# Dual attention, the block-scaled feed-forward and 32-head attention: three stages of a decoder kernel made one pipeline over 192 heads

## The chip, the cores and the metric

The kernel runs on one core of a Trainium2 chip. The metric is the device time of one execution in microseconds (us). PE is TensorE, DVE VectorE, ACT ScalarE, POOL GpSimd, SP the engine that issues DMAs.

## What is computed

The residual stream x has 4 batches of 256 tokens and 256 channels, in float32. Four layers follow each other, each with an attention-like part and a feed-forward part, eight sublayers in all. Only three of them matter here; each reads the layer norm of x over the channels and adds its result, times a gain, to x.

```python
# layer 2, attention: 16 heads of 16 channels; the last 16 of 256 context rows are "dca" rows
q = LN(x @ Wq + bq); k, v = heads(y_main @ Wkv + b); k = LN(k)      # LN over the 16 channels of a head
ctx = softmax(q k^T / 4) v + softmax(q k_dca^T / 4) v_dca
x = x + tanh(g) * (ctx @ Wo + bo)
# layer 2, feed-forward: every 32 channels share an exponent, elements are rounded to few bits
def _mx_linear(x, w): return einsum(quantise_activation(x), quantise_weight(w))
x = x + tanh(g) * _mx_linear(silu(_mx_linear(h, w_gate)) * _mx_linear(h, w_up), w_down)     # 256 -> 1024 -> 256
# layer 3, attention: 32 heads of 8 channels, 256 keys, rotary positions on q and k
x = x + tanh(g) * (softmax(rope(q) rope(k)^T / sqrt(8)) v @ Wout + bout)
```

A token's result depends on its own batch alone, and in the feed-forward on the token alone.

## The kernel before

The program holds x in SBUF as X (128 partitions, 8 tiles of 128 tokens) and runs eight sublayers one after another: `mamba`, `fq`, `rms`, `glu`, `dual`, `mx`, `rope`, `moe`, numbered 0 to 7. Each sublayer has one function per engine. Semaphores are set by hand, and the order of every engine is the order in which the code is written. Between two sublayers stands `sublayer_end`: every engine drains and waits for the other three compute engines. A sublayer begins with `stats_vector` and `stats_gpsimd` (a small chain over the statistics of all 8 tiles: DVE, then one power on POOL, then DVE).

`dual` (the attention of layer 2, 64 heads: 4 batches of 16) and `rope` (the attention of layer 3, 128 heads: 4 batches of 32) share the code of `narrow_heads`. It first prepares batch 0 in order: keys, values, x normalised and turned, queries, keys and queries turned into channel rows, keys masked by POOL. Then it loops over the heads n. PE computes the scores of two heads ahead (`score_pair`, L1597), turns the exponentials of head n with 4 transposes (`turn`, L1607), every fourth head multiplies by the values (`values`, L1621), every eighth turns the outputs back (L1631). DVE takes the maximum (L1898), copies the turned heads of even n (L1905) and divides (L1916, L1920). ACT takes the exponential (L1757) and copies the turned heads of odd n (L1765). The results of PE's transposes and small products go through a ring of three PSUM banks (4, 5, 7), in an order that `planned()` lists. The tables `AT2` and `AT3` say at which head of a batch each step of the next batch's preparation (k, v, xt, q, kt, qt) and of the previous batch's output (`oct`, `y`, then `update` on DVE, L1926 to L1933) stands.

`mx` (the feed-forward of layer 2) works on pairs of tiles: `inputs` quantises two tiles of normalised x (512 elements per partition), PE turns them (L2256) and multiplies by gate and up (L2265), ACT applies Silu (L2207), DVE multiplies (L2144) and quantises 1024 elements in `hidden` (L685 to L712), POOL rounds (L705, L707), PE turns (L2275) and multiplies by the down weights (L2280), DVE updates X (L2156). The weights, quantised earlier in `rms`, are turned by 48 transposes at the head of `mx` (L2247) and copied by DVE and ACT; before that POOL copied half of them to another place in `glu` (L1230).

## Time and profile before

| | |
|---|---|
| three runs | 1344.86, 1342.02, 1344.61 us; median 1344.61 |
| the profiled execution | 1343.89 us, its span 1342.2 us |
| PE busy | 1010.3 us (75%) |
| DVE busy | 907.4 us (68%) |
| ACT busy | 604.0 us (45%) |
| POOL busy | 288.4 us (21%) |
| mean granted TensorE clock | 0.872 of full speed |

A page of the profile gives for each engine the time in which it executed something, and the chain of work that ended last, followed back from the last instruction. The program is a row of stages, so that a share of the whole says little. The stages are looked at by windows, in us from the span's start: `glu` 633 to 712, `dual` 712 to 876, `mx` 876 to 1015, `rope` 1015 to 1257, `moe` to the end.

### The profile page before, as it was taken

What the parts mean: (1) busy time and instruction counts of PE and PEld (TensorE: products, weight loads), DVE (VectorE), ACT (ScalarE), POOL (GpSimd) and SP (SyncE); (2) the same over time, 40 slices, a digit from 0 to 9 for tenths busy, and PEclk for the clock granted to TensorE, in tenths of its full rate; (3) what the DMA queues carried; (4) which work ended last, traced back from release to release, by engine and by line L of the source; (5) the groups of instructions that cost most, each with busy time, mean ns of one, the idle gap of its engine ahead of it and who ended that gap; (6) DMA issues with size and microseconds to landing.
All of it is one profiled execution on the core that took longest, in us unless ns stands there. A gap on an engine that the chain in (4) does not pass through costs nothing.

```text
span 1342.2 us, 17914 instructions
## 1 busy us (share of the span) xinstructions
PE 1010.3 (75%) x5575; PEld 686.6 (51%) x5576; DVE 907.4 (68%) x1586; ACT 604.0 (45%) x1433; POOL 288.4 (21%) x219
## 2 busy tenths in 40 slices
PE   2636665448999999997996899832335999999597
PEld 0212222327888888886454666611113666666254
DVE  7699996766888888876234676667883667777411
ACT  2323331335656665664213666621112676677421
POOL 4037774001111111111103222012233012010000
PEclk7768888758999999999897999976666899999799
DMA  8300000400000000001000000000000000000000
GB/s 261 88 0 0 0 0 0 160 1 1 1 1 1 1 1 1 1 1 38 26 0 0 1 1 1 1 0 0 0 0 1 1 1 1 2 1 1 1 0 31
DMA packets 21712, 21.16 MB, mean 16 GB/s; under 512 B 7608, under 2 KB 17792, under 8 KB 21632
## 3 DMA queue, kind: packets, MB, share of 16 engines
q1 hardware_dynamic: 21632, 20.16, 4.9%
q8 instruction: 42, 0.69, 0.2%
q14 instruction: 38, 0.31, 0.1%
HBM read 19.10 MB, written 1.05 MB: 15 GB/s over the span
## 4 chain that ended last, share of the span: by engine, by line
PE 52%; DVE 17%; DVEq 12%; issue 7%; ACT 6%; POOLq 2%; POOL 2%; ACTq 1%
DVEq L491 6%; PE PS L1597 6%; PE PS L1607 6%; PE PS L924 3%; PE PS L904 3%; PE PS L1273 3%; PE PS L1621 3%; PE PS L934 3%; PE PS L886 3%; PE PS L2408 2%; PE PS L943 2%; PE PS L2415 2%; ACT WORK L1757 2%; PE PS L914 2%; PE PS L1280 2%
## 5 line engine op out<-in xcount | busy, mean ns | idle before, releaser
L1757 ACT ACTIVATE WORK<-PS,WORK 128x256 f32<-128x256 f32 (+1 forms) x384 | 157.8, 472 | 41.9 <-DVE WORK L1898 41.7
L1898 DVE TENSOR_REDUCE WORK<-PS 128x2 f32<-128x512 f32 (+1 forms) x192 | 121.2, 674 | 80.0 <-PE PS L1597 79.5
L1607 PE MATMUL PS<-ident,WORK 128*128 128x128 f32 x768 | 118.4, 288 | 13.3 <-ACT WORK L1757 12.5
L316 POOL TENSOR_TENSOR WORK<-WORK 128x1024 f32<-128x1024 f32 x32 | 103.6, 3258 | 82.3 <-DVE WORK L500 82.3
L355 PE MATMUL PS<-WORK,ident 128*128 128x512 f32 x128 | 78.8, 764 | 51.3 <-POOL WORK L316 51.3
L1607 PEld LDWEIGHTS PS<-ident,WORK 128*128 128x128 f32 x768 | 85.6, 144 | 53.6 <-issue 27.4
L1597 PE MATMUL PS<-WORK 32*128 32x256 f32 (+1 forms) x768 | 108.8, 413 | 1.4 <-POOL WORK L1451 1.0
L878 POOL TENSOR_TENSOR WORK<-WORK 128x256 f32<-128x256 f32 x64 | 45.6, 714 | 286.6 <-ACT WORK L993 286.2
L500 DVE TENSOR_TENSOR_SCAN WORK<-WORK 128x1024 f32<-128x1024 f32 x32 | 94.4, 2988 | 4.4 <-issue 4.4
L1597 PEld LDWEIGHTS PS<-WORK 32*128 32x128 f32 x768 | 66.6, 193 | 34.7 <-issue 20.1
L414 ACT ACTIVATE WORK<-WORK 128x1020 f32<-128x1020 f32 x32 | 36.6, 1146 | 99.7 <-DVE WORK L500 81.4
L355 PEld LDWEIGHTS PS<-WORK,ident 128*128 128x128 f32 x128 | 28.8, 241 | 96.3 <-POOL WORK L316 72.0
L1006 ACT ACTIVATE WORK<-PS,WORK 128x256 f32<-128x256 f32 x128 | 70.4, 553 | 10.0 <-DVE WORK L1084 10.0
L934 PE MATMUL PS<-ARENA,WORK 128*128 128x256 f32 x256 | 70.9, 399 | 0.5 <-ACT WORK L1015 0.5
L189 POOL TENSOR_TENSOR rstd<-st,mhalf 128x8 f32<-128x8 f32 x8 | 13.1, 1643 | 265.7 <-DVE st L181 265.7
L924 PE MATMUL PS<-WORK 128*128 128x256 f32 x256 | 67.3, 386 | 2.8 <-DVE WORK L1090 2.8
L1905 DVE COPY WORK<-PS 128x512 f32<-128x512 f32 x96 | 65.4, 682 | 2.6 <-PE PS L1607 2.6
L886 PE MATMUL PS<-XT,ARENA 128*128 128x256 f32 x256 | 66.5, 384 | 0.6 <-ACT WORK L999 0.6
L904 PE MATMUL PS<-WORK 128*128 128x256 f32 x256 | 65.8, 380 | 0.0
L1765 ACT ACTIVATE WORK<-PS 128x512 f32<-128x512 f32 x96 | 57.5, 599 | 8.0 <-PE PS L1607 7.7
L1080 DVE TENSOR_REDUCE WORK<-PS 128x2 f32<-128x512 f32 x64 | 44.1, 689 | 23.0 <-PE PS L904 22.3
L924 PEld LDWEIGHTS PS<-WORK 128*128 128x128 f32 x256 | 47.4, 192 | 23.6 <-issue 13.5
(296 smaller groups left out, 2094.9 us busy)
## 6 DMA issues: line engine op xcount, KB each, us to landing
ARENA<-in_L_qkv SPq DMA_DIRECT2D x1, 4096.0 KB, 16.7
ARENA<-in_L_wo SPq DMA_DIRECT2D x1, 2048.0 KB, 22.3
ARENA<-in_L_w SPq DMA_DIRECT2D x2, 1024.0 KB, 6.3
X<-in_x SPq DMA_DIRECT2D x1, 1024.0 KB, 6.0
WORK<-in_L_gate SPq DMA_DIRECT2D x1, 1024.0 KB, 5.8
WORK<-in_L_up SPq DMA_DIRECT2D x1, 1024.0 KB, 8.4
WORK<-in_L_down SPq DMA_DIRECT2D x1, 1024.0 KB, 10.3
out<-X SPq DMA_DIRECT2D x1, 1024.0 KB, 4.4
```

The source lines that it names most:

```text
L316: nc.gpsimd.tensor_tensor(m_hc[:, g, :], m_h2[s][:, g, :], m_cs[:, s, :], ALU.mult).then_inc(hc_ready, 1)
L355: last = nc.tensor.matmul(PS[:, 4 + HALF * g + k, :], ident[:, :], m_hc[:, g, k * BANK:(k + 1) * BANK], start=False, stop=False, skip_grou ...
L491: dve.drain()
L500: nc.vector.tensor_tensor_scan(m_h2[s][:, g, :], m_da[:, g, :], m_dbu[:, g, :], 0.0, ALU.mult, ALU.add).then_inc(da_free, 1)
L886: last = nc.tensor.matmul(PS[:, query_bank(n), 0:S], w_qkv[:, h, k * P:(k + 1) * P], XT[:, k, b * S:(b + 1) * S], start=k == 0, stop=k == 1)
L904: last = nc.tensor.matmul(PS[:, n % 2, l * S:(l + 1) * S], r_q[:, n % 3, l * P:(l + 1) * P], r_knt[:, n // GH % 3, n % GH, :], start=True, ...
L924: last = nc.tensor.matmul(PS[:, 3, 0:S], r_ctx[:, LT * b + k, :], r_pt[:, n % 2, k, :], start=k == 0, stop=k == LT - 1)
L934: last = nc.tensor.matmul(PS[:, 4, l * D:(l + 1) * D], r_ut[:, n % 2, l * P:(l + 1) * P], w_om[:, h, :], start=h == 0 and l == 0, stop=h = ...
L1597: last = nc.tensor.matmul(PS[:, n % AHEAD, l * S:l * S + KEYS], qt[rows, b % 2, g, l * P:(l + 1) * P], km[rows, b % 2, g, j, 0:KEYS], star ...
L1607: last = nc.tensor.transpose(bank(("turn", n))[:, k * S + l * P:k * S + (l + 1) * P], pr[:, n % AHEAD, l, k * P:(k + 1) * P], ident[:, :])
L1757: last = nc.scalar.activation(pr[:, n % AHEAD, l, 0:KEYS], PS[:, n % AHEAD, l * S:l * S + KEYS], ACT.Exp, bias=nm[:, n % AHEAD, l:l + 1])
L1898: nc.vector.tensor_reduce(nm[:, n % AHEAD, :], PS[:, n % AHEAD, :].rearrange("p (l k) -> p l k", l=LT)[:, :, 0:KEYS], AX.X, ALU.max, negat ...
```

## The change

`dual`, `mx` and `rope` become one sublayer, `pipe`. SUBLAYERS goes from 8 to 6. There is one loop over 192 heads: 64 of `dual`, then 128 of `rope`, with one table of due times. The feed-forward of a batch is cut into some 20 pieces (7 for its two tiles of x, 11 for each tile's hidden part), and each piece is put behind a head: the pieces of batch b stand at heads 25 + 32b to 55 + 32b. Layer 3's batch 0 starts at head 64, as soon as that batch's feed-forward is through.

Within that:

- The statistics of x are formed per batch (`batch_stats`, two `bn_aggr`), and the reciprocal root is taken on ACT (Ln, Exp) in place of POOL's power.
- Silu becomes gate times up on DVE (L2264, L2266 of the changed kernel), the sigmoid as Exp, Ln, Exp on ACT, and a product on POOL (L1650), so that ACT keeps one table of functions.
- The rounding of x moves from DVE to POOL (L1644, L1646); the rounding of the hidden part stays on POOL (L1656, L1658). One buffer set serves all tiles where two stood.
- The weights of the feed-forward are turned at the head of `glu` (`turn_weights`, L1589), copied by DVE and ACT there, and POOL's copy is dropped.
- The values' buffers of `rope` are cleared by POOL inside the pipeline, those of `dual` by DVE in the wait for POOL's power.

```diff
-SUBLAYERS = 8
+SUBLAYERS = 6
...
         def glu_vector(dve, u):
-            stats_vector(dve, u)
+            def some_weights():
+                copy_weights(dve, nc.vector.tensor_copy, 0)
+                copy_weights(dve, nc.vector.tensor_copy, 2)
+
+            stats_vector(dve, u, some_weights)
+            copy_weights(dve, nc.vector.tensor_copy, 4)
...
         def glu_scalar(act, u):
             tables(act, "silu")
+            for n in range(1, W_BANKS, 2):
+                copy_weights(act, nc.scalar.copy, n)
             turn_scalar(act, 1, u)
...
-        AT2 = dict(xn=0, k=0, kd=1, xt=2, v=4, q=5, kt=9, kdt=10, qt=11, dout=4, oct=6, y=8, ds=7, pdt=13, ksum=3, kroot=4,
-                   qsum=7, qroot=8, dexp=8, dsum=9)
-        AT3 = dict(xn=6, xt=8, q=9, k=12, v=14, qt=16, kt=18, oct=5, y=7)
+        AT_DUAL = dict(xn=-16, k=-16, kd=-15, xt=-14, sqk=-14, ksum=-13, kroot=-12, v=-12, sck=-11, q=-11, sqq=-10, qsum=-9,
+                       qroot=-8, kt=-7, scq=-7, kdt=-6, qt=-5, km=-5, diag=-4, ds=7, dexp=8, dsum=9, dprob=10, pdt=13,
+                       dout=19, oct=20, y=22)
+        AT_ROPE = dict(k=-14, rotk=-13, v=-13, kt=-10, km=-8, xn=-7, xt=-6, q=-5, rotq=-4, qt=-3, oct=37, y=39)
+        MX_FIRST, MX_STEP = 24, 32
+        AT_MX = dict(mxn=1, mscale=2, mscale2=3, mround=4, mclip=5, mxq=6, mxqt=7)
+        AT_MX_TILE = dict(mg0=8, mg1=10, msig=12, msig2=13, mmul=14, mamax=15, mc=16, miclip=17, miround=18, miqt=20, mdown=22)
+        MX_TILE = 9
...
+            def mx_gate_up(t, h):
+                if t % 2 == 0 and h == 0:
+                    pe.wait_ge(*evicted(("mxq", t // 2)))
+                    pe.wait_ge(x_w_ready, W_BANKS)
+                for j, key in ((0, ("mg%d" % h, t)), (1, ("mu%d" % h, t))):
+                    free(pe, key)
+                    for k in range(2):
+                        last = nc.tensor.matmul(bank(key), x_xqt[:, t % 2, k * P:(k + 1) * P],
+                                                x_wgu[:, k, j, h * BANK:(h + 1) * BANK], start=k == 0, stop=k == 1)
+                    last.then_inc(h_t, 1)
+            def mx_hidden_turn(t):
+                pe.wait_ge(x_iq_ready, t + 1)
...
+            def mx_sigmoid_begin(t):
+                act.wait_ge(*evicted(("mu1", t)))
+                nc.scalar.activation(x_e, x_e, ACT.Exp, scale=-1.0)
+                act.drain()
+                nc.scalar.activation(x_e, x_e, ACT.Ln, bias=ones[:, 0:1])
+            def mx_sigmoid_end(t):
+                act.drain()
+                nc.scalar.activation(x_e, x_e, ACT.Exp, scale=-1.0).then_inc(x_sig, 1)
...
+            def mx_product(t):
+                pool.wait_ge(x_sig, t + 1)
+                nc.gpsimd.tensor_tensor(x_in, x_in, x_e, ALU.mult).then_inc(x_mul, 1)
+            def mx_round_hidden(t):
+                pool.wait_ge(x_iclip, t + 1)
+                if t > 0:
+                    pool.wait_ge(*filled(("miqt", t - 1)))
+                nc.gpsimd.tensor_tensor(x_r, x_r, x_c, ALU.add)
+                pool.drain()
+                nc.gpsimd.tensor_tensor(x_iq, x_r, x_c, ALU.subtract).then_inc(x_iq_ready, 1)
...
+            def mx_gate_times_up(t, h):
+                dve.wait_ge(*filled(("mu%d" % h, t)))
+                gate, half = x_e[:, h * BANK:(h + 1) * BANK], x_in[:, h * BANK:(h + 1) * BANK]
+                if t > 0:
+                    dve.wait_ge(x_mul, t)
+                nc.vector.tensor_scalar(gate, bank(("mg%d" % h, t)), LOWEST, None, ALU.max).then_inc(h_td, 1)
+                dve.drain()
+                nc.vector.tensor_tensor(half, gate, bank(("mu%d" % h, t)), ALU.mult).then_inc(h_td, 1)
+            def mx_scale_hidden(t):
+                dve.wait_ge(x_mul, t + 1)
+                if t > 0:
+                    dve.wait_ge(x_iq_ready, t)
+                mx_scales_begin(mx_i, x_in)
```

How the order of DVE moves. Before, in the `mx` stage, DVE quantises one tile's hidden part in one run (`WORK` is the work buffer, `PS` PSUM):

```order
L2144 TENSOR_TENSOR WORK<-WORK,PS 128x1024
L685 TENSOR_REDUCE WORK<-WORK 128x32
L686 TENSOR_SCALAR WORK<-WORK 128x1024
L690 TENSOR_SCALAR WORK<-WORK 128x32
L692 TENSOR_SCALAR WORK<-WORK 128x32
L693 TENSOR_SCALAR WORK<-WORK 128x32
L694 TENSOR_SCALAR WORK<-WORK 128x32
L696 SCALAR_TENSOR_TENSOR WORK<-WORK 128x1024
L710 TENSOR_TENSOR WORK<-WORK 128x1024
L712 TENSOR_TENSOR WORK<-WORK 128x1024
```

In the changed kernel the same steps of one tile stand between the maxima (L2192) and copies (L2200) of heads; here heads 72 to 74 on DVE, with the next tile's gate times up (L2264, L2266) right behind:

```order
L2200 COPY WORK<-PS 128x512
L691 TENSOR_SCALAR w_x_small<-w_x_small 128x32
L693 TENSOR_SCALAR w_x_small<-w_x_small 128x32
L694 TENSOR_SCALAR w_x_small<-w_x_small 128x32
L695 TENSOR_SCALAR w_x_small<-w_x_small 128x32
L697 SCALAR_TENSOR_TENSOR ARENA<-ARENA,w_x_small 128x1024
L711 TENSOR_TENSOR ARENA<-ARENA,w_x_small 128x1024
L713 TENSOR_TENSOR ARENA<-ARENA,w_x_small 128x1024
L2264 TENSOR_SCALAR ARENA<-PS 128x512
L2266 TENSOR_TENSOR ARENA<-ARENA,PS 128x512
L2192 TENSOR_REDUCE WORK<-PS 128x2 x2
L2200 COPY WORK<-PS 128x512
```

The run of one tile is now cut in three, by heads; but nothing of a head stands between the scales (L691 to L697), the two clips (L711, L713) and the product behind them, and the maxima of the next two heads come after all of it.

PE, before, inside `rope`: scores of two heads (L1597), two heads turned (L1607, 8 in all), values of four (L1621), outputs turned back (L1631):

```order
L1597 MATMUL PS<-WORK 128x256 x4
L1607 MATMUL PS<-ident,WORK 128x128 x8
L1631 MATMUL PS<-ident,WORK 128x128 x4
L1597 MATMUL PS<-WORK 128x256 x4
L1607 MATMUL PS<-ident,WORK 128x128 x8
L1621 MATMUL PS<-WORK 32x256 x8
```

In the changed kernel, heads 61 to 65, the end of `dual` and the start of `rope`: x's quantised tiles are turned (L1860) and the gate and up products (L1870) put in between, and there is neither a stage's end nor a stage's start:

```order
L1822 MATMUL PS<-WORK,XT 32x256 x8
L1798 MATMUL PS<-WORK 128x256 x4
L1808 MATMUL PS<-ident,WORK 128x128 x4
L1860 MATMUL PS<-ident_b,w_x_xq 128x128 x4
L1808 MATMUL PS<-ident,WORK 128x128 x4
L1798 MATMUL PS<-WORK 128x256 x4
L1808 MATMUL PS<-ident,WORK 128x128 x4
L1870 MATMUL PS<-ARENA,w_x_xqt 128x512 x4
L1808 MATMUL PS<-ident,WORK 128x128 x4
```

The scores of the first two `rope` heads (L1798, heads 64 and 65) stand before the turns of the last two `dual` heads (L1808, heads 62 and 63).

## Rows read from the trace of the kernel before

**Rows 1.** Busy time by windows; columns: window, length, then each engine, clock, DMA.
```profile
core 0: us, PE busy (x) PEld busy (x) DVE busy (x) ACT busy (x) POOL busy (x), PEclk, DMA share, GB/s
728.00:869.00 141.00, 125.97 (x1013) 89.61 (x1014) 92.44 (x167) 90.71 (x219) 33.84 (x41) 0.96 0.01 1
869.00:879.00 10.00, 5.59 (x59) 4.64 (x59) 4.29 (x14) 1.88 (x2) 1.20 (x1) 1.00 0.01 2
877.00:1020.00 143.00, 50.31 (x263) 25.80 (x261) 109.13 (x153) 27.37 (x33) 39.14 (x17) 0.62 0.00 0
1020.00:1030.00 10.00, 5.39 (x16) 3.93 (x16) 3.23 (x13) 1.69 (x3) 3.28 (x3) 0.66 0.00 1
1030.00:1252.00 222.00, 204.60 (x1728) 140.96 (x1728) 146.89 (x282) 154.65 (x373) 26.48 (x22) 0.96 0.01 1
```

**Rows 2.** Chain that ended last, last `dual` values to first `rope` scores: start, us.
```profile
866.65 1.10 PE PS L1621 x16
...
1034.64 2.10 PE PS L1597 x16
```

**Rows 3.** The same chain, the query product of batches in `dual` and in `rope`.
```profile
745.02 1.75 PE PS L1529 x8
...
779.67 1.93 PE PS L1529 x8
...
1109.65 1.97 PE PS L1529 x8
...
1164.10 1.97 PE PS L1529 x8
```

**Rows 4.** Groups by line and form, 1034 to 1254 us: busy, mean ns, idle before and releaser.
```profile
L1757 ACT ACTIVATE WORK<-PS,WORK 128x256 f32<-128x256 f32 x256 | 107.2, 478 | 33.8 <-DVE WORK L1898 33.6
L1898 DVE TENSOR_REDUCE WORK<-PS 128x2 f32<-128x512 f32 x128 | 82.3, 686 | 54.5 <-PE PS L1597 54.0
L1905 DVE COPY WORK<-PS 128x512 f32<-128x512 f32 x64 | 43.6, 682 | 1.0 <-PE PS L1607 1.0
```

**Rows 5.** Groups by line and form in the `mx` stage, 877 to 1019.5 us.
```profile
L705 POOL TENSOR_TENSOR WORK<-WORK 128x1024 f32<-128x1024 f32 x8 | 18.8, 2347 | 91.7 <-DVEq L2149 91.7
L686 DVE TENSOR_SCALAR WORK<-WORK 128x1024 int32<-128x1024 int32 x8 | 13.8, 1731 | 0.0
L696 DVE SCALAR_TENSOR_TENSOR WORK<-WORK 128x1024 f32<-128x1024 f32 x8 | 9.8, 1226 | 0.6
```

**Rows 6.** Timeline of PE in the `mx` stage from 925 us: start, us, instruction.
```profile
925.15 1.89 PE L2265 MATMUL PS<-WORK 128*128 128x512 bf16 x8 [1.43 <-DVEq L2145]
926.87 0.61 PE L2275 MATMUL PS<-ident_b,WORK 128*128 128x128 bf16 x8
929.17 1.05 PE L2280 MATMUL PS<-WORK 128*128 128x256 bf16 x8 [1.69 <-ACT WORK L2213]
```

**Rows 7.** Two more windows, inside `rope` (columns as in rows 1), and the chain at `update`.
```profile
1040.00:1052.00 12.00, 12.00 (x66) 7.63 (x64) 4.88 (x9) 7.21 (x17) 0.00 (x0) 0.58 0.00 0
1100.00:1112.00 12.00, 9.69 (x76) 6.85 (x72) 6.46 (x13) 6.86 (x16) 0.00 (x0) 1.00 0.00 1
...
1105.35 0.69 DVE WORK L1926
...
1107.72 1.19 DVE WORK L1898 x2
```

**Rows 8.** Timelines of DVE and POOL in `mx`: an exponent mask beside POOL's rounding.
```profile
902.25 2.82 DVE L686 TENSOR_SCALAR WORK<-WORK 128x1024 int32<-128x1024 int32 x1
...
902.18 2.34 POOL L707 TENSOR_TENSOR WORK<-WORK 128x1024 bf16<-128x1024 f32 x1 [0.15 <-issue]
```

**Rows 9.** One line of `mamba`: duration ns min/median/max, first and last start.
```profile
L500 DVE TENSOR_TENSOR_SCAN WORK<-WORK x32: 2258/2280/3822, 80.7 to 214.7; 128x1024 f32<-128x1024 f32 x32
```

**Rows 10.** Timeline at the head of `mx`: the weights turned and copied.
```profile
876.82 2.84 PE L2247 MATMUL PS<-ident_b,ARENA 128*128 128x128 bf16 x48 [2.87 <-DVEq L122]
...
880.67 1.90 ACT L2178 COPY WORK<-PS 128x1024 bf16<-128x1024 bf16 x2
```

More of the change, by code:

```diff
@@ L2101, in build, with __init__, place, head_at @@
-        x_iqt = c5.take(I2 // 2, dt=BF16)
-        x_clipped = sem("x_clipped")
+        class Layer:
+            def __init__(self, H, HD, keys, first, group, w_q, w_kv, w_o, b_o, mask, gate, dual):
+                self.H, self.HD, self.keys, self.first, self.group = H, HD, keys, first, group
+                self.w_q, self.w_kv, self.w_o, self.b_o, self.mask, self.gate, self.dual = w_q, w_kv, w_o, b_o, mask, gate, dual
+                self.HG, self.HT = H // 2, 32 // HD
+            def place(self, i):
+                g, k = divmod(i, self.HG)
+                return g, k % 4, k // 4
+            def head_at(self, i):
+                g, r, j = self.place(i)
+                return g * self.HG + r * self.HT + j
@@ new lines, in build @@
+        AT_MX_TILE = dict(mg0=8, mg1=10, msig=12, msig2=13, mmul=14, mamax=15, mc=16, miclip=17, miround=18, miqt=20, mdown=22)
+        MX_TILE = 9
+        due = {}
+        for c in range(GROUPS):
+            for name, at in (AT_DUAL if c < B else AT_ROPE).items():
+                n = start_of(c) + at
+                if n >= 0 and (c > 0 or at >= 0):
+                    assert (name, n) not in due, (name, n)
+                    due[name, n] = c
+        for b in range(B):
+            for name, at in AT_MX.items():
+                due[name, MX_FIRST + MX_STEP * b + at] = b
+            for name, at in AT_MX_TILE.items():
+                for s in range(2):
+                    n = MX_FIRST + MX_STEP * b + MX_TILE * s + at
+                    assert (name, n) not in due, (name, n)
+                    due[name, n] = 2 * b + s
@@ new lines, in build @@
+        for y in range(TOTAL // 8):
+            due["back", 8 * y + 11] = y
+        stat_events = sorted([(start_of(b) + AT_DUAL["y"], 0, b) for b in range(B)] +
+                             [(MX_FIRST + MX_STEP * b + MX_TILE + AT_MX_TILE["mdown"], 1, b) for b in range(B)])
+        stat_index = {(kind, b): k for k, (n, kind, b) in enumerate(stat_events)}
+        stat_root = {n + 1: (kind, b) for n, kind, b in stat_events}
+        assert len(stat_root) == 2 * B
+        RING = (4, 5, 7)
+        used, owner, ordinal = {}, [], []
@@ new lines, in use @@
+        def use(key, who):
+            used[key] = len(owner)
+            ordinal.append(owner.count(who))
+            owner.append(who)
+        for key, who in (("k", "d"), ("kd", "d"), ("v", "d"), ("xt", "a"), ("q", "d"), ("kt", "a"), ("qt", "a"), ("kdt", "a")):
+            use((key, 0), who)
+        for n in range(TOTAL + 40):
+            if n < TOTAL:
+                use(("turn", n), "a" if n % 2 == 1 else "d")
+            for key, who in (("back", "d"), ("k", "d"), ("kd", "d"), ("v", "d"), ("xt", "a"), ("q", "d"), ("dout", "d"),
+                             ("oct", "a"), ("y", "d"), ("ds", "d"), ("kt", "a"), ("kdt", "a"), ("qt", "a"), ("pdt", "a"),
+                             ("mxq", "a"), ("mg0", "d"), ("mu0", "d"), ("mg1", "d"), ("mu1", "d"), ("miqt", "a"), ("mdown", "d")):
+                c = due.get((key.replace("mu", "mg"), n))
+                if c is not None:
+                    use((key, c), who)
@@ new lines, in build @@
+        h_t = sem("h_t")
+        h_td = sem("h_td")
+        h_ta = sem("h_ta")
+        h_xn = sem("h_xn")
+        h_s = sem("h_s")
+        h_m = sem("h_m")
+        h_p = sem("h_p")
+        h_ot = sem("h_ot")
+        h_ots = sem("h_ots")
+        h_km = sem("h_km")
+        h_kr = sem("h_kr")
+        h_qr = sem("h_qr")
+        h_sq = sem("h_sq")
+        h_ss = sem("h_ss")
+        h_rs = sem("h_rs")
+        h_dx = sem("h_dx")
+        h_dr = sem("h_dr")
+        h_pd = sem("h_pd")
+        h_kb = sem("h_kb")
@@ new lines, in filled, with evicted, bank, bank_b @@
+        def filled(key):
+            return h_t, used[key] + 1
+        def evicted(key):
+            i = used[key]
+            return (h_td if owner[i] == "d" else h_ta), ordinal[i] + 1
+        def bank(key):
+            return PS[:, RING[used[key] % 3], :]
+        def bank_b(key):
+            return PSB[:, RING[used[key] % 3], :]
+        def free(pe, key):
+            i = used[key] - 3
+            if i >= 0:
+                pe.wait_ge(h_td if owner[i] == "d" else h_ta, ordinal[i] + 1)
```

1599 lines of the change are left out of this document (745 added, 854 removed).

## The prediction

> **What bounds the kernel now.** I read the windows first. In `dual` PE is busy 125.97 of 141 us and in `rope` 204.60 of 222, at a clock of 0.96; in `mx` it is busy 50.31 of 143 at 0.62, while DVE has 109.13 [rows 1]. So the two attentions hang on PE and the feed-forward on DVE. The chain agrees: from batch to batch the query product of `rope` starts 1164.10 - 1109.65 = 54.45 us apart, 1.70 per head, and in `dual` 779.67 - 745.02 = 34.65 us apart, 2.17 per head [rows 3]. Between the last `dual` values (end 867.75) and the first `rope` scores (1034.64) stand 166.9 us without a head [rows 2]: `dual`'s last output, `mx`, and the fill of `rope`. The change is about these 166.9 us. The groups tell what is left on the other engines: in `rope`, DVE waits 54.0 us for PE's scores, 13.5 per batch, ACT 33.6 us for DVE's maxima [rows 4].
>
> **The sum, against the profiled execution's 1343.9 us** (0.7 under the median of the runs shown).
>
> 1. The 166.9 us without heads go: -166.9.
>
> 2. Work of the batch at the seam stays. `dual`'s last output and `rope`'s first preparation were 5.59 and 5.39 us of PE in the windows around, the second at a clock of 0.66 [rows 1]; at full clock that is about 5.2 + 3.3. They now stand between heads: +8.5.
>
> 3. The clock. `rope` started on a cold PE: 0.58 in 1040 to 1052, with PE busy 12.00 of 12 [rows 7]. Its first 14 us or so ran at the lower level, 1.2 GHz instead of 2.4, and would take half: -7. There is no idle stretch ahead of it any more.
>
> 4. The feed-forward on PE. At the full clock a tile costs 1.89 (gate and up, 8 products) + 0.61 (turn) + 1.05 (down) = 3.55 us [rows 6]. These include pipeline ends that follow-on work hides; with 4 small turns of x, I take 28 us for 8 tiles: +28.
>
> So far 1343.9 - 166.9 + 8.5 - 7 + 28 = **1206.5**: what comes if PE stays the only bound.
>
> 5. The feed-forward on DVE, which is the open term. Per tile: absolute maximum, scaling and two clips of 1024 elements at 1.23 each, 4.9; the exponent mask 1.73 in `mx`, where it waited for POOL, and about 0.6 without [rows 5, 8], I take 1.2; four small ones 0.9; gate times up now in two halves, each a read of 512 from PSUM and a product, 4 x 0.68 by the copy of the same width [rows 4], 2.7; update and statistics 1.0. That is 10.7, two tiles 21.4; x itself is 512 wide and has the same steps, 4.3; per-batch statistics 0.5. In all 26 us per batch of 32 heads, 104 for the four. DVE has 146.89 / 4 = 36.7 in a `rope` batch of 54.45 [rows 1, 3]: 62.9 with the feed-forward, against PE's 54.45 + 7 = 61.5. The two are level, so that neither hides the other any more. In `dual`, 32 heads hold 46.2 of DVE + 26 = 72 against PE's 69.3 + 7 = 76.
>
> Averages would give +1.5 per batch. But the work comes in lumps: at heads 15 to 17 of a batch's schedule DVE gets maximum and mask, scales, two clips and the next tile's product, some 8 us on top of 3 heads' own 3.5, in the time of 5 to 6 us of PE. PE cannot run far ahead: it needs the maximum of head n + 4 two pairs later. `rope` already shows what a lump does: where `update` stands (2.4 us of DVE, from 1105.35 to the next maximum at 1107.72), PE is busy only 9.69 of 12 us [rows 7], so a lump of 2.4 costs 2.3. A pair of heads has slack of about (54.45 - 36.7) / 16 = 1.1 us on DVE, plus 0.6 of PE's own new work. Twelve pairs of a batch hold the 26 us; 26 - 12 x 1.7 = 5.6 us is not absorbed even if each pair's slack is used fully. To this I add 4 for the chain ACT - POOL - DVE - PE (the sigmoid is two more ACT passes over 1024 elements, about 1 us each by the copies of that width [rows 10], in front of a head's exponential; POOL's rounding, 2 x 2.35 us, has three heads until PE needs it, and the masking of `rope`'s keys stands in the same queue), and 2 for the batch's start: the queries are asked for 5 heads ahead and turned 3 ahead, where they had 16 and more, and a rotation on DVE, one on POOL and a copy on ACT lie between. 12 per batch: **+48**. Ends of this term: 0, and 26 x 4 = 104, every feed-forward operation of DVE delaying PE in full.
>
> 6. Head of `glu`: 48 turns took 2.84 us and ACT's copies about 1 us each (1.90 for two) [rows 10]. PE is free there, DVE has the wait for POOL's power, but ACT's third copy ends about 1 us after that power: +1. At the head of `dual` the clearing of values goes into POOL's wait: -1. Together 0. That cover is POOL's power; without it DVE's two copies of 0.6 would show.
>
> Sum: 1206.5 + 48 = 1254.5; I give **1254 us**.
>
> **A rule weighed.** In `mx` the exponent mask took 2.82 us beside a POOL rounding from 902.18 to 904.52: it got through 0.5 us after POOL's end [rows 8]. And in `mamba`, where POOL multiplies beside every second scan of DVE, the scan's shortest was 2.26 us and its longest 3.82 [rows 9]. So DVE and POOL do hinder each other, and the change gives POOL more to do just where DVE is short. My 12 per batch holds 1.5 for it. The Trainium skill, page "SBUF — State Buffer", section "Who interferes with whom", states that a DVE operation in a two-port mode or with two SBUF inputs and a GpSimd operation exclude each other for the whole instruction. By that rule (estimate from POOL's time share of a third, its 2.35 us and four exposed DVE steps in each of 12 quantisations) some 19 us would go to waiting rather than 6, and the sum would be 1267. The scan's row, 1.56 us between shortest and longest, agrees with such a wait in size.
>
> **The rivals.**
>
> - *PE alone.* The lumps fit into the slack of four heads' buffers, and the time is 1206.5, up to 1222 with a few stalls. For it: DVE's and PE's sums are level, and `dual` has room. Against: the 9.69 of 12 us at `update`.
> - *DVE and POOL in each other's way.* POOL's work in the feed-forward doubles nearly (a product and two roundings of 2.35 per tile, two of 1.06 per batch for x, 65 us), at heads whose masks and rotations it also holds. If nearly all of DVE's 104 us shows, or half of it and as much again in waits for POOL, the time is 1206.5 + 85 to 104 = 1292 to 1311.
> - *The in-order queues expose the whole chain (slower).* Every piece stands in one queue with the heads. If a tile's chain ACT, POOL, DVE, PE holds the heads throughout, the 138 us of `mx` come back, with POOL's roundings 8 x 4.7, the product 8 x 2.35 and the sigmoid's extra passes 8 x 2.0: 211, of which 28 are in the sum. 1206.5 + 183 = 1390. It decides from 34 us of stalls per batch on instead of 12. Against it: the pieces stand 1 to 3 heads apart, 2 to 5 us, about as long as each takes.
> - *The change does not do what it says*, i.e. the order is not interleaved: excluded by the order shown above.
>
> **How the numbers follow.** My case, stalls of 4 to 21 us per batch, 1222 to 1290: 0.77. PE alone, below 1222: 0.10. DVE and POOL in each other's way, above 1290 and still faster: 0.10. No change: 0.01. Slower: 0.02. The range 1222 to 1290 leaves out a little over 2 in 10 and is not carried further. A measurement of this kernel tells about 0.2% from no change, 2.7 us; nearly all cases lie far beyond. Faster 0.97, same 0.01, slower 0.02.
>
> **What would show it.** No stretch without scores from the first `dual` head to the last `rope` head; TensorE's clock at full from there to the end of `rope`; the 192 heads in some 435 us (437.6 would be PE's 389 and the stalls). The batches of 32 heads that hold feed-forward at 72 to 76 us in `rope`, the last, without, at 54.5. PE's idle time put down to ACT's exponentials, those waiting for DVE's maxima, which wait for nothing; DVE busy over 85% in the middle. POOL's rounding 2.35 us or longer. Wrong would be: PE busy over 95% there (PE alone), DVE operations of the feed-forward much longer than in `mx` (POOL in the way), PE waiting mainly for x_iq_ready or the queries' copy (the chain).

## The result and the profile after

| | before | changed | ratio, 95% interval | forecast |
|---|---|---|---|---|
| time, us (median) | 1343.39 | 1322.23 | 0.9849 [0.9825, 0.9873] | 1254 (1222 to 1290) |
| profiled execution: time / span | 1343.9 / 1342.2 | 1321.98 / 1320.1 | | |
| first to last scores of the 192 heads | 513.0 | 495.9 | | "some 435" in the text, 423.6 by its own sum |

The change is faster by 21 us, where I had forecast 90: 1.5%, clear of noise but under 2%. It does do what it says: there is no stretch without heads any more. But the 192 heads, which by the sum of the prediction were to take 423.6 us (513.0 - 166.9 + 8.5 - 7 + 28 + 48), take 495.9: 72.3 more. The prediction's text says some 435, with 389 for PE; the sum gives 375.6 for PE, and I can't derive the 389. Everything below goes by the sum. Ahead of the heads 4.8 us went in the profiled executions (the first scores are at 725.3 instead of 730.1), behind them 0.2.

The windows of the changed kernel, with the columns of [rows 1]:
```profile
725.30:789.00 63.70, 55.77 (x391) 39.90 (x392) 38.73 (x70) 35.25 (x88) 18.88 (x20) 0.88 0.00 1
789.00:1170.00 381.00, 296.01 (x2109) 192.88 (x2109) 263.70 (x497) 210.55 (x469) 117.07 (x74) 0.87 0.00 1
1170.00:1222.00 52.00, 49.61 (x434) 33.87 (x434) 36.42 (x71) 37.32 (x92) 1.64 (x2) 1.00 0.00 1
```
The middle one is where feed-forward stands between heads. No engine fills it: PE is busy 78% of it, DVE 69%, at a clock of 0.87. I had expected DVE above 85% and the clock full. In the last window, without a feed-forward, PE is busy 95% at the full clock.

The query product of each batch, from PE's timeline (start, us), against [rows 3]; the first row is of `dual`'s last batch:
```profile
825.25 1.89 PE L1731 MATMUL PS<-w_q,XTS 128*128 128x256 f32 x8
897.87 1.89 PE L1731 MATMUL PS<-w_q,XTS 128*128 128x256 f32 x8
...
992.90 1.89 PE L1731 MATMUL PS<-w_q,XTS 128*128 128x256 f32 x8
...
1081.79 1.89 PE L1731 MATMUL PS<-w_q,XTS 128*128 128x256 f32 x8
...
1169.39 1.89 PE L1731 MATMUL PS<-w_q,XTS 128*128 128x256 f32 x8
```
A batch of 32 `rope` heads with feed-forward takes 95.0, 88.9 and 87.6 us. Forecast were 72 to 76; before it was 54.45 without.

Groups by line and form between 789 and 1170 us, which answer to [rows 4]:
```profile
L2005 ACT ACTIVATE WORK<-PS,WORK 128x256 f32<-128x256 f32 x188 | 78.2, 477 | 58.1 <-DVE WORK L2192 57.8
L2192 DVE TENSOR_REDUCE WORK<-PS 128x2 f32<-128x512 f32 x94 | 60.3, 683 | 56.8 <-PE PS L1798 56.6
```
Both wait: ACT's exponentials 57.8 us for DVE's maxima, and the maxima 56.6 us for PE's scores. So DVE is late and idle in turn. What that looks like is in the timeline at a lump of the second `rope` batch, that is, several wide pieces of DVE with no maximum between them (start, us, instruction, in brackets the idle time before it):
```profile
1022.42 1.13 PE L1798 MATMUL PS<-WORK 32*128 32x256 f32 x8
1022.52 0.69 DVE L2227 TENSOR_TENSOR WORK<-PS,w_bo 128x512 f32<-128x512 f32 x1 [1.19 <-PE PS L1850]
1023.32 0.75 DVE L2231 SCALAR_TENSOR_TENSOR X<-WORK,tg,X 128x512 f32<-128x512 f32 x1
1023.48 1.09 PE L1808 MATMUL PS<-ident,WORK 128*128 128x128 f32 x8
1024.14 0.75 DVE L170 BATCH_NORM_STATS2 bn<-X 128x6 f32<-128x256 f32 x2
...
1024.81 1.20 DVE L686 TENSOR_REDUCE w_x_small<-ARENA 128x32 f32<-128x1024 f32 x1
1025.93 0.68 DVE L687 TENSOR_SCALAR ARENA<-ARENA 128x1024 int32<-128x1024 int32 x1
1026.53 1.28 DVE L2192 TENSOR_REDUCE WORK<-PS 128x2 f32<-128x512 f32 x2
1027.25 0.84 ACT L2005 ACTIVATE WORK<-PS,WORK 128x256 f32<-128x256 f32 x2 [5.02 <-DVE WORK L2192]
...
1028.46 1.03 PE L1870 MATMUL PS<-ARENA,w_x_xqt 128*128 128x512 bf16 x2 [3.46 <-DVE WORK L2200]
```
The scores were ready at 1023.55. Ahead of their maxima stand the output's update, its statistics, the feed-forward's maximum and mask; ACT has nothing for 5.02 us, then PE nothing for 3.46. PE's waits between 789 and 1170 us (us in total, times, longest):
```profile
PE PS L1808 <- ACT WORK L2005: 31.3, 24, 2.6
PE PS L1832 <- DVE WORK L2200: 13.9, 8, 2.6
PE PS L1870 <- DVE WORK L2200: 10.8, 7, 3.5
PE PS L1878 <- POOL ARENA L1658: 10.0, 5, 2.4
PE PS L1798 <- ACT WORK L1980: 3.5, 2, 1.7
PE PS L1738 <- POOL WORK L1610: 3.5, 3, 1.2
```
Exponentials and copies come first, as forecast; POOL's rounding (L1658) is fourth with 10.0.

### The profile page after: what moved, and what is told of

It reads as the page before. It is cut to its first block, busy times and chain, and to the rows that moved or that the text cites. A ratio compares the mean times of both kernels' runs of the same rounds, so it can differ in the third digit from the quotient of the medians.

```text
span 1320.1 us, 17921 instructions
## 1 busy us (share of the span) xinstructions
PE 1024.9 (78%) x5576; PEld 693.7 (53%) x5576; DVE 894.8 (68%) x1610; ACT 618.4 (47%) x1463; POOL 322.8 (24%) x235
## 4 chain that ended last, share of the span: by engine, by line
PE 46%; DVE 15%; DVEq 11%; issue 11%; ACT 7%; POOL 5%; POOLq 3%; ACTq 2%
DVEq L493 6%; PE PS L1808 4%; PE PS L1798 4%; PE PS L925 4%; PE PS L905 3%; PE PS L1282 3%; PE PS L935 3%; PE PS L887 3%; PE PS L1822 2%; PE PS L2445 2%; PE PS L944 2%; PE PS L2452 2%; PE PS L915 2%; PE PS L1289 2%; ACT WORK L2005 2%
## 5 line engine op out<-in xcount | busy, mean ns | idle before, releaser
L2192 DVE TENSOR_REDUCE WORK<-PS 128x2 f32<-128x512 f32 (+1 forms) x192 | 121.0, 672 | 105.7 <-PE PS L1798 105.3
L1808 PE MATMUL PS<-ident,WORK 128*128 128x128 f32 x768 | 128.7, 300 | 45.6 <-ACT WORK L2005 37.9
L1808 PEld LDWEIGHTS PS<-ident,WORK 128*128 128x128 f32 x768 | 90.2, 151 | 93.5 <-ACT WORK L2005 63.5
L1798 PE MATMUL PS<-WORK 32*128 32x256 f32 (+1 forms) x768 | 115.7, 427 | 3.9 <-ACT WORK L1980 3.5
L1798 PEld LDWEIGHTS PS<-WORK 32*128 32x128 f32 x768 | 70.5, 201 | 45.6 <-issue 26.7
L2200 DVE COPY WORK<-PS 128x512 f32<-128x512 f32 x96 | 65.4, 681 | 3.7 <-PE PS L1808 3.7
L191 POOL TENSOR_TENSOR rstd<-st,mhalf 128x8 f32<-128x8 f32 x6 | 9.9, 1642 | 227.5 <-DVE st L181 227.5
```

The lines of the kernel that those rows point to most:

```text
L1798: last = nc.tensor.matmul(PS[:, n % AHEAD, l * S:l * S + L.keys], qt[rows, c % 2, g, l * P:(l + 1) * P], km[rows, c % 2, g, j, 0:L.keys], ...
L1808: last = nc.tensor.transpose(bank(("turn", n))[:, k * S + l * P:k * S + (l + 1) * P], pr[:, n % AHEAD, l, k * P:(k + 1) * P], ident[:, :])
L2192: nc.vector.tensor_reduce(nm[:, n % AHEAD, :], PS[:, n % AHEAD, :].rearrange("p (l k) -> p l k", l=LT)[:, :, 0:where(n)[0].keys], AX.X, AL ...
```

## The experiments

The theories: **A** VectorE's lumps ahead of the maxima, **B** GpSimd's queue, **C** ScalarE's lumps, **D** the clock as a loss of its own against **E** the clock as a mere sign, **F** what a step costs by standing in the queues, **G** the attentions' own new positions, **H** places rather than sums. Times are medians in us.

### One engine's steps narrowed

In dve_thin, act_thin and pool_thin every instruction and wait stays, with 32 elements in place of 1024 or 512 (128 in ScalarE's copy of the turned hidden part); the other values are left out. all_thin takes the three together and narrows PE's pieces too: 32 columns of gate and up, one turn and one down product of eight. As an example, from act_thin and pool_thin:
```diff
-                nc.scalar.activation(x_e, x_e, ACT.Exp, scale=-1.0)
+                nc.scalar.activation(x_e[:, 0:32], x_e[:, 0:32], ACT.Exp, scale=-1.0)
-                nc.gpsimd.tensor_tensor(x_in, x_in, x_e, ALU.mult).then_inc(x_mul, 1)
+                nc.gpsimd.tensor_tensor(x_in[:, 0:32], x_in[:, 0:32], x_e[:, 0:32], ALU.mult).then_inc(x_mul, 1)
```


> The changed kernel, with VectorE's steps of the feed-forward (clamp and product, absolute maximum, mask, scaling, both clips) done on 32 elements of each row instead of 1024 or 512; every instruction, wait and position stays, the rest of the values is left out. Theory A (VectorE's lumps stand ahead of the heads' maxima): they carry most of what the merged pipeline loses, so the time falls from 1322 to 1245 to 1270, and the clock rises above 0.93. Theory B (GpSimd's queue: the rounding comes late for TensorE's turn of the hidden layer): 1300 or more. Theory C (ScalarE's wide steps stand ahead of the exponentials): 1285 to 1310.

> The changed kernel, with ScalarE's steps of the sigmoid on 32 of 1024 elements and its copy of the turned hidden layer on 128 of 1024; the rest of these values is left out. Seven tiles' steps of 1.06 + 1.15 + 1.06 + 1.02 us shrink to some 0.2 to 0.3 each. My prediction had no term for them. Theory C: the exponentials wait behind them as the maxima do behind VectorE's, 1285 to 1300. Theory A: under 10 us, 1312 to 1322.

> The changed kernel, with GpSimd's steps of the feed-forward (product, both roundings, of 1024 or 512 elements at 2.35 or 1.27 us) on 32 elements; the rest of the values is left out. Theory B: the stalls at the hidden layer's turn and at the rotated keys and queries go, and with them the clock's drops, 1285 to 1295; VectorE's steps beside them get shorter too. Theory A: 1308 to 1318.

> All three at once, and TensorE's products and turns of the feed-forward narrowed too (32 columns of gate and up, one turn and one product of eight). What is left is the merged pipeline with empty steps. My prediction's sum for it: 1206.5 - 28 + 6 = 1184.5, if the seam, the clock and the gone stretch were sized right. If the merged pipeline itself costs something (its queues, its positions), it is 1200 or more. With single runs of the other three, it also shows whether their gains add up (they overlap if one stall has several causes).

| | time | against 1322.2 | ratio to before |
|---|---|---|---|
| dve_thin | 1287.28 | -35 | 0.9596 [0.9543, 0.9648] |
| act_thin | 1313.55 | -9 | 0.9792 [0.9703, 0.988] |
| pool_thin | 1305.78 | -16 | 0.9734 [0.9705, 0.9762] |
| all_thin | 1240.63 | -82 | 0.9248 [0.9221, 0.9275] |

DVE is the largest single part, but less than Theory A said: 1287.3 is above its 1245 to 1270, the clock stayed at 0.89, and the time lies in C's range. act_thin lies in A's range and not in C's; its two times are 10 apart, and its interval overlaps that of the changed kernel. pool_thin lies between the ranges of A and B. And 1240.6 with nearly empty steps is 56 above my sum of 1184.5: most of the miss is not in the width of the steps. The expectation had named that case (a merged pipeline that itself costs something, 1200 or more), but none of the theories explained it; it led to the next group. The three single runs add up to 60; PE's own widths (PE busy falls from 1024.9 to 982.5 us) are in all_thin alone.

### What is left without a feed-forward

no_mx takes all pieces out of the table but the statistics, so that the feed-forward's result is left out; thin_shift is the narrowed kernel with other positions:
```diff
-        AT_MX = dict(mxn=1, mscale=2, mscale2=3, mround=4, mclip=5, mxq=6, mxqt=7)
-        AT_MX_TILE = dict(mg0=8, mg1=10, msig=12, msig2=13, mmul=14, mamax=15, mc=16, miclip=17, miround=18, miqt=20, mdown=22)
+        AT_MX = {}
+        AT_MX_TILE = dict(mdown=22)
```
```diff
-                n = start_of(c) + at
+                n = start_of(c) + at - (4 if c > B and name in ("xn", "xt", "q", "rotq") else 0)
-                due[name, MX_FIRST + MX_STEP * b + at] = b
+                due[name, MX_FIRST + MX_STEP * b - 6 * (b > 0) + at] = b
```


> The changed kernel without the feed-forward: none of its pieces on any engine, only the statistics per batch at the same place; the two attentions stand at the positions of the change. The narrowed kernel (all steps there, but nearly empty) took 1240.6, my prediction's sum for it was 1184.5, and for this one it is 1206.5 - 28 = 1178.5. Theory F (a step costs by standing in the queues: its fixed time, its waits, and the banks that it takes of the ring of three, whatever its width): 1190 to 1208, so that 33 to 50 us of the narrowed kernel's surplus go. Theory G (the attentions themselves got slower, by the seam and by a query product that stands 2 heads ahead of its turn instead of 7): 1225 or more.

> The narrowed kernel (1240.6) with the feed-forward of batches 1 to 3 six heads earlier and the chain of the rotary queries (normalise, turn, product, rotation) of the last three batches four heads earlier, so that their turn follows the product by 6 heads, as before the change, and no longer stands between the pieces for x. Theory G: the slow eight heads (18.8 us for heads 88 to 96 against 11.2 before) come down by 3 us each, 1226 to 1232. Theory F: within 4 us of 1240.

no_mx took 1210.58 (0.9017 [0.8991, 0.9043]): 32.1 above my 1178.5, and 30.0 under all_thin, between the range of F (1190 to 1208) and that of G (1225 or more): each holds about half. thin_shift took 1230.60 (0.9166 [0.9037, 0.9295]), 10 less than all_thin, but its two times lie 14.5 apart; as its eight heads from 88 on took 20.8 us and not less than 18.8, the gain is not where G put it, and it stays inconclusive.

Time of eight heads each, and of one whole `rope` period of 32, from the start of one's maximum to that of the eighth (32nd) after it (worked out from the traces):
```
heads      before   no_mx  fill_no_mx  all_thin   after  fill_after
  8- 16     16.77   19.27       17.04     19.27   19.27       17.03
 16- 24     18.07   19.28       19.34     19.27   19.27       19.34
 24- 32     17.98   21.82       19.88     21.84   23.32       21.19
 40- 48     17.98   21.94       19.88     22.93   27.94       30.93
 48- 56     11.84   15.18       15.24     16.02   25.09       26.11
 88- 96     11.20   17.66       17.72     18.77   22.38       21.80
 96-104     11.63   11.63       11.73     14.84   16.37       16.31
104-112     18.31   13.42       13.42     16.02   22.30       22.37
112-120     13.31   14.17       14.23     14.33   27.96       27.96
 96-128     54.45   56.87       57.10     63.98   88.89       89.01
```
Two things stand out without any feed-forward. In `rope`, heads 88 to 96 take 6.5 us more and 104 to 112 take 4.9 less: the queries' preparation stood at heads 8 to 16 of a batch and is now at 25 to 29, with the turn 2 heads behind the product. The timeline of no_mx there:
```profile
1000.72 1.89 PE L1731 MATMUL PS<-w_q,XTS 128*128 128x256 f32 x8
...
1002.65 0.42 DVE L2129 TENSOR_TENSOR WORK<-PS,a_cos 128x256 f32<-128x256 f32 x1 [0.69 <-PE PS L1731]
...
1004.15 1.64 POOL L1610 TENSOR_TENSOR WORK<-WORK 128x256 f32<-128x256 f32 x2 [7.76 <-DVE WORK L2132]
1004.70 0.84 ACT L2003 ACTIVATE WORK<-PS,WORK 128x256 f32<-128x256 f32 x2 [2.53 <-DVE WORK L2190]
...
1005.84 0.66 PE L1738 MATMUL PS<-ident,WORK 128*128 128x128 f32 x4 [1.14 <-POOL WORK L1610]
```
Product, four rotations, GpSimd's two and the turn form one chain with nothing between, and the maxima stand behind the rotations. What this gathering costs is read from a whole period, heads 96 to 128, which holds one such preparation in each kernel: 2.4 us in no_mx, 2.65 in fill_no_mx. I had put 2 for it, so that this price was nearly right; the two rows above only show where it moved.

Heads 48 to 56 take 3.4 us more because the keys and values of the first `rope` batch, which stood in the stretch without heads, are now prepared there, from head 50 on.

And in `dual`, heads 8 to 16 take 2.5 us more although no feed-forward stands there. PE's timeline of no_mx, then of fill_no_mx (below), at the same heads:
```profile
746.55 1.08 PE L1798 MATMUL PS<-WORK 32*128 32x240 f32 x8
747.56 0.66 PE L1808 MATMUL PS<-ident,WORK 128*128 128x128 f32 x4
750.83 0.66 PE L1808 MATMUL PS<-ident,WORK 128*128 128x128 f32 x4 [2.62 <-ACT WORK L2003]
751.32 0.60 PE L1738 MATMUL PS<-ident,WORK 128*128 128x128 f32 x4
751.85 1.67 PE L1822 MATMUL PS<-WORK,XT 128*32 128x256 f32 x16
753.46 1.97 PE L1798 MATMUL PS<-WORK 32*128 32x240 f32 x8
```
```profile
745.64 1.08 PE L1798 MATMUL PS<-WORK 32*128 32x240 f32 x8
...
747.15 2.35 PE L1808 MATMUL PS<-ARENA,ident_b 128*128 128x256 bf16 x20
749.93 0.65 PE L1812 MATMUL PS<-ident,WORK 128*128 128x128 f32 x4 [0.43 <-ACT WORK L2007]
...
750.95 1.07 PE L1826 MATMUL PS<-WORK,XT 128*32 128x256 f32 x16
751.95 1.08 PE L1798 MATMUL PS<-WORK 32*128 32x240 f32 x8
```
In no_mx, PE idles 2.62 us; 1.4 us after the end of that wait, at 752.2, the granted clock falls to its lower level, 1.2 GHz, and the same eight scores take 1.97 instead of 1.08.

### The clock

warm3 puts three extra products ahead of every head's turn; the fill kernels put as many as fit into PE's traced idle time, and only there:
```diff
+            FILL = {9: 20, 24: 13, 25: 11, 40: 13, 41: 13, 56: 10, ...}
             def turn(n):
-                pe.wait_ge(h_p, n + 1)
                 free(pe, ("turn", n))
+                for k in range(FILL.get(n, 0)):
+                    nc.tensor.matmul(bank(("turn", n))[:, 0:D], ident_b[:, :], x_wd[:, 0, :], start=True, stop=True)
+                pe.wait_ge(h_p, n + 1)
```


> The changed kernel, with three extra bf16 products of 256 columns before each head's turn for heads 40 to 183, into the bank that this turn overwrites, ahead of its wait for the exponentials: about 0.33 us of TensorE per head where it now stands idle for 0.5. Results stay. Theory D (the clock's drops after stalls are a loss of their own: 95 us of busy TensorE at half clock, up to 47 lost): the low stretches mostly go and the time falls to 1280 to 1300. Theory E (the lower clock only fills time in which TensorE would have waited for VectorE anyway): the granted clock rises and the time stays at 1316 to 1328.

> The changed kernel without the feed-forward (1210.6), with 3 to 20 extra bf16 products (0.11 us each at the full clock) ahead of those 17 turns before which its trace shows TensorE idle for over 0.5 us, as many as fit into that idle time; they go into the bank that the turn overwrites. TensorE's queue gets no later by them, so the clock is tested alone. There, 49.9 us of the heads ran at the low level, 43.0 of it busy. Theory D (the clock's drops are a loss of their own while TensorE is the bound): heads 8 to 16 take 16.8 instead of 19.3 us, the whole 10 to 18 us less, 1193 to 1201. Theory E (they cost nothing): 1208 to 1212 at a higher clock.

> The same with the changed kernel: 253 extra products in front of 26 turns, in TensorE's idle time alone. Of its 495.9 us of heads 111.5 are at the low level. Theory D: 15 to 30 us less, 1292 to 1307. Theory E (TensorE is not the bound there, so that a faster TensorE only waits longer for VectorE's maxima): 1316 to 1322, with the 3 to 8 us that the two attentions' own drops cost as the most that can be had.

warm3: 1330.61 (0.9904 [0.9872, 0.9935]), slower by 8 and outside both ranges, though the low clock in the heads (summed over the trace's clock records) fell from 111.5 to 53.4 us. It mixes the clock's gain with PE's added work. The two fill kernels part them. fill_no_mx: 1196.24 (0.8908 [0.8861, 0.8955]), 14.3 less, with 9.0 us of low clock instead of 49.9, as D expected. fill_after: 1317.13 (0.9808 [0.9754, 0.9863]), 5.1 less, with 73.9 instead of 111.5, in E's range; its interval overlaps that of the changed kernel, so that the 5.1 are near the noise. Windows of no_mx and of fill_no_mx over the same heads 8 to 16 (columns as in [rows 1]):
```profile
743.00:763.00 20.00, 17.38 (x140) 12.39 (x128) 11.28 (x21) 12.36 (x29) 6.68 (x9) 0.83 0.00 1
```
```profile
743.00:760.00 17.00, 15.74 (x144) 11.73 (x144) 10.86 (x20) 12.32 (x30) 6.28 (x9) 1.00 0.01 1
```
Where PE is the bound, D holds: 0.35 us for each us of low clock taken away. In the changed kernel it is 0.14 on the whole. Heads 112 to 120 don't tell why: they take 27.96 us in both, but the low clock is there in both too, 14.5 and 14.4 us, since filling did not reach it. Where it did, at heads 80 to 88, 10.8 us less of low clock gave 1.5 us; in warm3, heads 112 to 120 had 11.1 less and gave 1.1. That fits E. But heads 40 to 48 and 72 to 80 got 3 us longer each by filling, for a reason that I did not trace, and take part of the gain back. That the bound sets the price is argued, then, and not shown.

The Trainium skill, page "TensorE: Matmul & The Clock Gate", section "Terms", puts the penalty at the throttled time times the share of pulses left out. By it, with half of the pulses left out, an estimate for the 37.6 us taken from fill_after is 19 us; measured are 5.1. For the 40.9 us of fill_no_mx it is 20 against 14.3. It is an upper end here.

### The places

```diff
             for n in range(TOTAL):
+                if ("miround", n) in due:
+                    mx_round_hidden(due["miround", n])
                 if ("sqk", n) in due:
```
```diff
-                due[name, MX_FIRST + MX_STEP * b + at] = b
+                due[name, MX_FIRST + MX_STEP * b - 2 * (b > 0) + at] = b
```
These are pool_first and shift2. sched2, sched3 and sched4 replace the rule of positions by a table, a place for each tile's and each batch's piece, with maximum and mask, and the two clips, as pieces of their own. The tables come from going through the four queues and their waits with the durations of the changed kernel's rows, and keeping what let the last head end first. Some rows of sched4, which like sched3 also places `rope`'s preparation and gives even heads' copies to ACT:
```diff
-                use(("turn", n), "a" if n % 2 == 1 else "d")
+                use(("turn", n), "a" if on_scalar(n) else "d")
-        AT_MX_TILE = dict(mg0=8, mg1=10, msig=12, msig2=13, mmul=14, mamax=15, mc=16, miclip=17, miround=18, miqt=20, mdown=22)
+            mg0=(30, 42, 62, 72, 91, 103, 118, 128),
+            mamax=(34, 46, 68, 79, 96, 108, 124, 136),
+            miclip=(41, 48, 71, 81, 101, 110, 128, 141),
```
copies is the changed kernel with these 39 copies given to ACT, and nothing else changed.

> The changed kernel, with GpSimd's rounding of the hidden layer first among its pieces of an iteration instead of last, so that it no longer stands behind the rotation that waits for VectorE. Theory B (the order of GpSimd's queue makes the stall of TensorE's turn of the hidden layer): 10 us less, 1308 to 1315. Theories A and C: within 3 us of 1322, since GpSimd was narrowed to nothing for only 16 us.

> The changed kernel with another table of positions for the feed-forward's pieces (tile by tile instead of every 32 heads alike; maximum and mask, and the two clips, apart), chosen so that no two wide VectorE or ScalarE pieces fall between the same two pairs of maxima, nor beside the output's update or the rotations. Same work, same results. Theory A+C (lumps in front of maxima and exponentials cost, not the sum of the work): 1275 to 1290. If the sum of the work on VectorE is what costs (895 us of it stay): 1310 or more.

> The kernel with the other positions and the three extra products per head as well. If the clock is a loss of its own (Theory D), it stands another 15 to 30 under the one without them, 1250 to 1270; by Theory E it stands level with it.

> The changed kernel (full widths) with the feed-forward of batches 1 to 3 two heads earlier, nothing else. The lump of maximum, mask and scales then no longer falls on the head of the attention's output update (VectorE 2.4 us), nor the start of x on the rotations. Theory H (what costs is which pieces fall between the same two pairs of maxima): 8 to 13 us less, 1309 to 1315. If it is the amount of work per batch: within 4 us of 1322.

> The changed kernel with positions of its own for each tile's and each batch's pieces, the rotary attention's preparation included, and with 42 of the 96 copies that VectorE made of turned probabilities given to ScalarE (0.60 us there for 0.68). Same work, same results. Theories A, C and H together: 1250 to 1268. If only the first table's gain (1284.5) can be had by places, it stays at 1280 or more, and then the sum of the work bounds.

> The changed kernel, with 39 of VectorE's 96 copies of turned probabilities made by ScalarE, all positions as they are. VectorE loses 39 x 0.68 = 27 us of work, ScalarE gets 39 x 0.60 = 23 more, which lies in front of exponentials in turn. If the sum of VectorE's work bounds the stretches with a feed-forward, 20 to 27 us less, 1295 to 1302. If only what stands between two pairs of maxima counts, and ScalarE's lumps count too: 5 to 12 us less, 1310 to 1317.

> The kernel of the second table of positions (1267.4, with 73.8 us of its heads at the low clock) with 191 extra products in TensorE's idle time ahead of 24 turns. With the feed-forward spread, VectorE is less of a bound than in the changed kernel (where filling gave 5 us) and more than without a feed-forward (14 us): 6 to 12 us less, 1255 to 1261. Theory E: within 3 us.

> A third table, from the same rule as the second, carried further, with 39 copies on ScalarE. If places still decide, 3 to 8 us under the second table, 1259 to 1264. If the second table had reached what the sums of the work allow, within 2 us of 1267.

> The kernel of the third table (1258.5) with 175 extra products in TensorE's idle time ahead of 16 turns, as the second table had them. There, filling gave 9.7 us; 70.5 us of the third table's heads are at the low clock, 73.8 were in the second: 6 to 11 us less, 1247 to 1253. Results stay those of the reference. If the third table's places fell worse for the clock, within 3 us of 1258.

| | time | ratio to before |
|---|---|---|
| pool_first | 1314.83 | 0.9786 [0.9749, 0.9823] |
| shift2 | 1316.78 | 0.9808 [0.978, 0.9837] |
| copies | 1320.08 | 0.9831 [0.9769, 0.9893] |
| sched2 | 1284.52 | 0.9561 [0.9529, 0.9592] |
| sched2_warm | 1286.09 | 0.9572 [0.9539, 0.9606] |
| sched3 | 1267.36 | 0.944 [0.9407, 0.9473] |
| fill_sched3 | 1257.63 | 0.9366 [0.9345, 0.9387] |
| sched4 | 1258.45 | 0.9376 [0.9359, 0.9392] |
| fill_sched4 | 1251.89 | 0.9317 [0.9296, 0.9339] |

sched2 does the same work in other places and is 38 us faster: H and A+C hold, and the sum of the work does not bound. sched3 and sched4 add the preparation's places and the copies; sched4 stands 64 us under the changed kernel. The copies alone gained 2 us, where 20 to 27 or 5 to 12 had been expected, and their two times are 14 apart: that speaks against the sum of DVE's work as the bound (DVE is busy 871.9 us instead of 894.8), but what the copies add in sched4's places no run shows. pool_first gained 7 us, in B's range and not within the 3 of A and C: a part of B holds. shift2 gained 5 where H expected 8 to 13, and its interval overlaps that of the changed kernel: it moved the lump off the update and onto other heads.

Filling gives 9.7 us in sched3 and 6.6 in sched4, for 27.3 and 41.0 us of low clock taken away, 0.36 and 0.16 us for each. If the price followed from how much DVE is the bound, sched4, the faster of the two, should not have the lower one; so these two leave that open. sched2_warm, which delays PE too, gained nothing again. The windows of sched4 over its heads:
```profile
725.00:1159.00 434.00, 379.66 (x2932) 260.12 (x2929) 318.93 (x597) 304.09 (x685) 132.77 (x96) 0.92 0.01 1
```
and of fill_sched4, the best of all, which beats both kernels:
```profile
725.00:1150.00 425.00, 383.84 (x3094) 265.69 (x3099) 320.86 (x598) 303.15 (x685) 132.10 (x94) 0.97 0.01 1
```
That these 425 us come near the 423.6 of my sum for the change itself is chance: they are another kernel's, and the terms of the sum are not met by it.

## Why the prediction was wrong

Two terms of the sum failed, by about the same amount: the heads without a feed-forward were put at 347.6 us and take 383.2, and the feed-forward was put at 28 + 48 = 76 and takes 112.7. By the prediction's own steps, in us of the stretch from first to last scores (no_mx 383.2, fill_no_mx 371.1, all_thin 412.6, changed kernel 495.9):

1. *The stretch without heads goes, -166.9.* Right. No head-free stretch is left, and PE does work through it.

2. *Seam, +8.5, and the cold start, -7: together +1.5.* Failed; it is 10.6. The seam is `dual`'s last output and `rope`'s first preparation, and they stand between heads 48 and 96 now. In fill_no_mx heads 48 to 56 take 3.4 more than before, and heads 56 to 96 take 83.7 against 73.8 (before, without the 166.9), 9.9 more, of which 2.65 are one gathered preparation of queries. I priced the seam by PE's busy time alone. No run parts it from the cold start.

3. *Clock full from `dual` to `rope`'s end.* Failed. The clock drops inside the heads: 111.5 us at the lower level. Its price is 12 to 14 us of the attentions' own time; filling gave 5.1 in the changed kernel. I took idle stretches to be long ones; a wait of 2.62 us could be enough.

4. *PE alone bounds the rest: 347.6 us of heads without a feed-forward.* Failed by 35.6 (383.2). Of it 12.1 are the clock, 9.1 the seam (10.6 instead of 1.5), 8.0 the queries' preparation gathered in eight heads of three `rope` batches (of these I had 2 per batch, in step 5), and 6.2 `dual`'s heads 8 to 48, whose cause stays open: outputs and update stand one or two heads earlier there, and no run undid that alone.

5. *The feed-forward, +28 on PE and +48 of stalls, 76.* Failed: it takes 112.7. Here 29.4 come already from nearly empty steps (DVE has 148 more instructions and 20.4 us more of busy time in all_thin than in no_mx), where the expectation of all_thin had left 6; 83.3 come from their widths, where it left 70. So the larger part of this term's error is what steps cost by standing in the queues; whether by their fixed times, their waits or the banks that they take, no run tells. The amount of work was not under-forecast: DVE is busy 894.8 - 807.4 = 87.4 us more, where I had 104. What failed is the reckoning that 12 pairs' slack takes up all but 5.6 us of a batch's 26. The stalls came to 21 us per batch instead of 12 (the 84.7 beyond PE's 28, over four batches), 7 of them with nearly empty steps. My reading is that slack is used up only by what falls between the same two pairs of maxima. In the timeline above the lump at heads 15 to 17 meets the update and its statistics, ACT and PE run dry behind it, and at other times DVE waits 56.6 us for scores. That places matter is shown by sched2, 38 us with the same work; that it is gap by gap is argued, and shift2 bore it out by half only.

6. *Head of `glu` and of `dual`, 0.* The first scores come 4.8 earlier: a small gain that I had at 0.

*The rule weighed.* The changed kernel's rotation on GpSimd and second clip on DVE, groups between 725 and 1240 us:
```profile
L1610 POOL TENSOR_TENSOR WORK<-WORK 128x256 f32<-128x256 f32 x16 | 20.7, 1310 | 71.5 <-DVE WORK L2134 71.5
...
L1658 POOL TENSOR_TENSOR ARENA<-ARENA 128x1024 bf16<-128x1024 f32 x8 | 18.8, 2348 | 1.1
...
L713 DVE TENSOR_TENSOR ARENA<-ARENA,w_x_small 128x1024 f32<-128x1024 f32 x8 | 11.7, 1465 | 0.6
```
and the same rotation and clip in sched2, where they stand elsewhere:
```profile
L1622 POOL TENSOR_TENSOR WORK<-WORK 128x256 f32<-128x256 f32 x16 | 13.1, 841 | 33.5 <-DVE WORK L2146 33.5
...
L2298 DVE TENSOR_TENSOR ARENA<-ARENA,w_x_small 128x1024 f32<-128x1024 f32 x8 | 9.8, 1226 | 0.7
```
The rotation takes 1310 ns against 841, and the clip 1465 against 1226. In the changed kernel the eight rotations of keys, which stand beside the clips, take 1.75 to 1.83 us, and the eight of queries 0.84; in dve_thin, with clips of 32 elements, all take 841 ns. The Trainium skill, page "SBUF — State Buffer", section "Who interferes with whom", says that a DVE instruction with two SBUF inputs contends with a GpSimd instruction that reads SBUF. These durations agree with it. POOL's rounding, 2348 ns as in [rows 5], was not lengthened. In all 7.6 us of POOL's and 2 of DVE's time were lengthened; my sum held 6 for this, the rule 19.

*The rivals.* "PE alone" and "the whole chain" are far off. "DVE and POOL in each other's way" (1292 to 1311) was the nearest in time, and the 84.7 us of stalls equal the 85 of its lower end, but its cause is not borne out: widths of DVE and POOL together carry 51 us, and the 9.6 above are all that these durations show of the two hindering each other. The range was too narrow by 32 us because two terms erred by some 36 each in the same direction, and it had been drawn from the stalls alone: with the heads' 35.6 at nothing, even its upper end of 21 us per batch, which is what the stalls came to, was not enough.

## What to carry to other kernels

When work is threaded into a pipeline with in-order queues, compare it with the slack of each gap that it goes into, counting what already stands there, and not with the slack of a batch: with the same work, other places gave 38 us here, and 64 with 39 copies moved to ACT as well. Give a piece a price for standing in the queues besides its width: nearly empty, the feed-forward's pieces still took 29 us. Cost what is moved along with it, here the seam (10.6 us where I had 1.5), by what it makes the heads wait and not by its busy time. And split a miss by kernels that empty the steps, then remove them: it showed that 66 of the 150 us that the heads take over their old time (495.9 against 513.0 - 166.9) were not in the width of any step. Compare only stretches that hold the same work: heads 88 to 160 hold three preparations after the change and two before.

## What was not expected of the hardware

- A clock drop after one wait of 2.62 us of an otherwise busy PE; the scores behind it take 1.97 us instead of 1.08. With twenty bf16 products of 0.12 us in the wait there is no drop (fill_no_mx).
- In pool_thin the same `dual` heads 8 to 16 ran at the full clock (16.97 us) without any filling and with the same wait, so that whether such a wait costs the clock is not told by its length alone.
- The low clock's price varies: 0.35 us for each us of it taken away in no_mx, 0.14 in the changed kernel, 0.36 in sched3, 0.16 in sched4. What sets it stays open.
